# Attention products of a four-layer graph kernel: the masked weights as the stationary operand instead of the moving one

## The chip, the cores and the metric

The kernel runs on one NeuronCore of a Trainium2 chip. Its time is the device time of one execution in microseconds (us). The engines that matter here are TensorE (PE in the rows; PEld is its loading of stationary operands), VectorE (DVE), ScalarE (ACT), GpSimd (POOL, which here only issues transfers) and SyncE (SP, transfers as well). A TensorE matmul keeps one operand stationary in the array (at most 128 x 128, loaded by a LDWEIGHTS) and streams the other one through it, one column after the other; the sums go to PSUM, 8 banks of 512 float32 per partition.

## The reference, cut to what matters

```python
N, DIN, F, H = 4096, 128, 64, 2
def _L0_gnn_ref(x, adj, kernels, att_kernels):
    conv = jnp.einsum('nd,hdf->hnf', x, kernels)
    a_self = jnp.einsum('hnf,hf->hn', conv, att_kernels[:, :F])
    a_neigh = jnp.einsum('hnf,hf->hn', conv, att_kernels[:, F:])
    scores = jax.nn.elu(a_self[:, :, None] + a_neigh[:, None, :], alpha=1.0)
    mask = jnp.exp(adj * NEG_BIG) * NEG_BIG
    p = jax.nn.softmax(scores + mask[None, :, :], axis=-1)
    out = jnp.einsum('hnm,hmf->hnf', p, conv)
    return out.transpose(1, 0, 2).reshape(N, H * F)
x = _layernorm(x + _L0_gnn_ref(x, adj, L0_gnn_kernels, L0_gnn_att_kernels), axis=-1)
x = _layernorm(x + _L1_gnn_ref(x, adj), axis=-1)       # adj.T @ x over the column sums of adj
x = _layernorm(x + _L2_gnn_ref(x, adj, L2_gnn_weight), axis=-1)   # x @ w_self + adj @ x @ w_agg
x = _layernorm(x + _L3_gnn_ref(x, adj, L3_gnn_weight, L3_gnn_self_weight), axis=-1)
```

x is 4096 x 128 in float32, adj 4096 x 4096 of zeros and ones. The change is in the first layer, in the product of p with conv for both heads.

## The kernel before

The first layer is cut into 128 units. A unit is one head, one of two blocks of 2048 rows of the result (BLOCKS), and one tile u of 128 neighbours. For a unit, ScalarE computes the exponentials of 128 neighbours x 2048 rows into `ering` (line 662, and line 659 for the part that is masked in PSUM), VectorE clips them with a floor into `xring` (line 943, `raw`) and multiplies the part that isn't masked yet by the mask (line 953, `weights`), and TensorE adds the product with the features into four PSUM banks (lines 474 to 485, `weigh`). `xring` has four buffers; VectorE may fill one when `pv_done` says that TensorE has read it. `convx` holds for each neighbour and head the 64 features and a column of ones, scaled, so that row 65 of the product becomes the sum of the weights, by which the result is divided later.

In `weigh` the 128 x 65 piece of `convx` is stationary and 512 columns of `xring` move, once for each of four rounds r, into bank 4 + r. The result is transposed: 65 partitions, one column for each row of the block. A float32 matmul appears in the trace as two records, two passes, each with its own load.

TensorE masks ahead: before the `weigh` of unit n it does the `mask` of unit n + 4 (AHEAD), lines 464 and 468: two matmuls of 512 columns in one unit, four in the next, by turns. The first six units have no mask of this kind, and the last four `weigh`s have no mask ahead of them.

The units of one block and head that lie together form a segment; there are six (16, 32, 16 units in each block), with the bounds STARTS and STOPS. At the end of a segment ScalarE copies the four banks to `oT` (`sums`, line 674, 65 x 512 each). TensorE transposes `oT` back by 16 transposes of 128 columns (`back`, line 494; four in each of four units, from two units after the end on, BACK_AT), and ScalarE copies four transposes at a time from bank 3 to `att` or `att_part` (`take`, line 685, 128 x 260, TAKE_AT). VectorE then adds the parts, divides and adds to x (`finish`, lines 1011 to 1024), and normalises. After the last segment nothing else of the layer is left to hide this: `back` stands between the first matmuls of the second layer (`members`, line 511, which for 16 of 32 node tiles need only the first block, normalised long before), and the two waits for `parts1_ready` 3 and 4 hold TensorE until x of the second block's two groups of eight tiles is normalised and split into halves.

All orders are written out by hand, and every wait is a semaphore in the code.

Of the kernel before, what the change touches and what calls it, by code (L numbers as in the profile page):

```python
# [21 lines left out]
def build(nc, x, adj, att_w, att_v, w2, w3, w3_self, out):  # L22
# [6 lines left out]
    P = 128  # L29
# [4 lines left out]
    GT = 4  # L34
    GW = GT * P
    NG = NT // GT
    BLOCKS = 2
    BT = NT // BLOCKS
# [25 lines left out]

    BACK_AT, TAKE_AT, FINISH_AT, SCALE_AT = 2, 6, 10, 9
    STATS_AT, NORMALISE_AT, LOW_AT = (15, 23), (25, 33), (30, 39)
# [12 lines left out]
    with ctx:  # L79
# [15 lines left out]
        eap = sb("eap", [P, HEADS, PW // P, P], bf16)  # L95
        oT = sb("oT", [FX, BW])
        att = sb("att", [P, BT, FX])
# [117 lines left out]
        acc_copied = sem("acc_copied")  # L215
        back_made = sem("back_made")
        back_taken = sem("back_taken")
        added = sem("added")
# [174 lines left out]
        def _(pe):  # L393
# [78 lines left out]
            def weigh(n):  # L472

                b, h, u = unit(n)
                pe.wait_ge(p_made, n + 1)
                if n in STARTS[:2]:
                    pe.wait_ge(conv_scaled, h + 1)
                for r in range(ROUNDS):
                    if n and n in STARTS:
                        pe.wait_ge(acc_copied, ROUNDS * (STARTS.index(n) - 1) + r + 1)  # L480
                    last = nc.tensor.matmul(ps[0:FX, 4 + r, :], convx[:, u, h, :],  # L481
                                            xring[:, n % XB, r * GW:(r + 1) * GW],
                                            start=n in STARTS, stop=n + 1 in STOPS)
                    if n + 1 in STOPS and r < ROUNDS - 1:
                        last.then_inc(acc_done, 1)
                last.then_inc(pv_done, 1)

            def back(g, r, bank):

                pe.wait_ge(acc_copied, ROUNDS * g + r + 1)  # L490
                if bank == 3 and g + r:
                    pe.wait_ge(back_taken, ROUNDS * g + r)
                for i in range(GT):
                    last = nc.tensor.transpose(ps[:, bank, i * P:i * P + FX],  # L494
                                               oT[:, (r * GT + i) * P:(r * GT + i + 1) * P], ident_f[0:FX, 0:FX])
                last.then_inc(back_made, 1)

            for n in range(UNITS):
                if n + AHEAD < UNITS:
                    mask(n + AHEAD)  # L500
                for g in range(SEGMENTS - 1):
                    if 0 <= n - STOPS[g] - BACK_AT < ROUNDS:
                        back(g, n - STOPS[g] - BACK_AT, 3)
                weigh(n)
# [27 lines left out]
            pe.wait_ge(parts1_ready, 2)  # L532
            pe.wait_ge(back_taken, ROUNDS * (SEGMENTS - 1))
            for r in range(ROUNDS):
                members(0, 2 * r, 2 * r + 2)
                back(SEGMENTS - 1, r, 4 + r)
            members(0, 2 * ROUNDS, BT).then_inc(l1_begun, 1)
            pe.wait_ge(l1_loaded[1], 16)
            pe.wait_ge(back_taken, ROUNDS * SEGMENTS)
            pe.sem_inc(passed, 1)  # L540
# [89 lines left out]
        def _(act):  # L630
# [34 lines left out]
            def sums(g):  # L665

                if g:
                    act.wait_ge(back_made, ROUNDS * g)
                for r in range(ROUNDS):
                    if r < ROUNDS - 1:  # L670
                        act.wait_ge(acc_done, (ROUNDS - 1) * g + r + 1)
                    else:
                        act.wait_ge(pv_done, STOPS[g])
                    nc.scalar.activation(oT[:, r * GW:(r + 1) * GW], ps[0:FX, 4 + r, :], ACT.Copy
                                         ).then_inc(acc_copied, 1)

            def take(g, r, bank):


                b, k = divmod(g, len(WIDTHS))  # L680
                act.wait_ge(back_made, ROUNDS * g + r + 1)
                if r == 0 and g > 1:
                    act.wait_ge(added, FREED[g])
                into = att if k else att_part
                nc.scalar.activation(into[:, r * GT:(r + 1) * GT, :],
                                     ps[:, bank, :].rearrange("p (i c) -> p i c", c=P)[:, :, 0:FX],
                                     ACT.Copy).then_inc(back_taken, 1)

# [41 lines left out]
            for n in range(UNITS):  # L730
# [4 lines left out]
                for g in range(SEGMENTS - 1):  # L735
                    if n == STOPS[g] + AHEAD - 1:
                        sums(g)
                    if 0 <= n - STOPS[g] - TAKE_AT < ROUNDS:
                        take(g, n - STOPS[g] - TAKE_AT, 3)
                for g in range(BT // LT):  # L740
# [3 lines left out]
            sums(SEGMENTS - 1)  # L744
            for r in range(ROUNDS):
                take(SEGMENTS - 1, r, 4 + r)
            for g in range(BT // LT, NT // LT):
# [68 lines left out]
        def _(dve):  # L816
# [187 lines left out]
            def finish(g, k, t0, t1, base):  # L1004
# [3 lines left out]
                if k == 0:  # L1008
                    dve.wait_ge(back_taken, ROUNDS * g + t1 // GT)
                if parts and k == 0:  # L1010
# [208 lines left out]
```

## Time and profile before

| | us |
|---|---|
| median of 3 runs | 1022.21 |
| all three | 1022.20 to 1022.49 |
| the profiled execution, its own time | 1021.85 |
| its span, first to last instruction | 1019.9 |
| PE busy in the span | 928.6 |
| DVE busy | 665.7 |
| ACT busy | 478.9 |

The first 107 us wait mostly for transfers of adj, which is cast and transposed; the units then run to 603.6 us, the second layer to some 724 us, and two more layers and the end follow. How to read it: a busy TensorE is not TensorE at its peak, since the records of matmuls that overlap are joined; what one matmul costs in a stream is the distance between the starts of two, not its duration. Durations are nanoseconds where "mean ns" or "duration ns" says so, otherwise us.

### The profile page before, as it was taken

The numbers are of one execution on the slowest core, as the hardware profiler recorded it, in microseconds if no ns is written. First come the engines' busy times: TensorE is split into PE (matmuls) and PEld (weight loads), VectorE is DVE, ScalarE is ACT, GpSimd is POOL, SyncE is SP. The second block draws the span as 40 slices with busy tenths as digits, with TensorE's granted clock in tenths as the row PEclk, the third lists the DMA queues.
The fourth block names the chain that finished last, engine by engine and source line by source line (L and its number), as shares of the span: only waits on it lengthen the run. The fifth ranks groups of instructions, "written<-read, shape, count | busy, mean of one in ns | idle before, by whom it ended". The sixth has DMA issues, their size and how long they took to land.

```text
span 1019.9 us, 11000 instructions
## 1 busy us (share of the span) xinstructions
PE 928.6 (91%) x3973; PEld 439.7 (43%) x3973; DVE 665.7 (65%) x1074; ACT 478.9 (47%) x586; POOL 28.0 (3%) x36
## 2 busy tenths in 40 slices
PE   6447799999999999999999998999999999999950
PEld 5112233333333333333333356888655554555530
DVE  5935798999889999999998954654431323001038
ACT  2414677676776776888767623222212122110123
POOL 0000010010000010000000000000000000000000
PEclk9677899999999999999999999999999999999985
DMA  8789499989932889336100001754675764747302
GB/s 137 88 93 132 35 76 88 103 83 64 100 75 50 115 58 64 53 82 174 34 0 1 1 11 44 205 145 123 145 165 108 141 140 107 162 91 160 82 0 83
DMA packets 269643, 92.30 MB, mean 90 GB/s; under 512 B 198880, under 2 KB 269216, under 8 KB 269216
## 3 DMA queue, kind: packets, MB, share of 16 engines
q1 hardware_dynamic: 235904, 74.75, 33.6%
q0 software_dynamic: 33280, 16.78, 23.6%
q8 instruction: 27, 0.44, 0.2%
q10 hardware_dynamic: 416, 0.20, 0.1%
q14 instruction: 16, 0.13, 0.0%
HBM read 89.59 MB, written 18.91 MB: 106 GB/s over the span
## 4 chain that ended last, share of the span: by engine, by line
PE 83%; DMA 10%; DVE 4%; ACT 2%; issue 1%; POOL 0%; DVEq 0%; ACTq 0%; POOLq 0%
PE ps L481 41%; PE ps L568 22%; PE ps L511 9%; DMA adj<-in_adj 7%; PE ps L464 4%; PE ps L468 4%; DMA mring<-adj 2%; PE ps L589 1%; PE ps L590 1%; ACT xn L699 1%; DVE xring L1180 1%; PE ps L578 1%; PE ps L494 1%; DVE xn L1151 1%; ACT ering L802 0%
## 5 line engine op out<-in xcount | busy, mean ns | idle before, releaser
L481 PE MATMUL ps<-xring,convx 128*65 128x512 f32 x1024 | 466.9, 600 | 13.4 <-DVE xring L953 13.4
L943 DVE SCALAR_TENSOR_TENSOR xring<-ea_row,floor_r,ering 128x2048 f32<-128x2048 f32 x128 | 300.3, 2346 | 61.6 <-ACT ering L662 31.9
L481 PEld LDWEIGHTS ps<-xring,convx 128*65 128x65 f32 x1024 | 141.4, 140 | 267.2 <-issue 243.9
L953 DVE TENSOR_TENSOR xring<-xring,mring 128x1024 f32<-128x1024 f32 (+2 forms) x128 | 194.4, 1520 | 0.0
L662 ACT ACTIVATE ering<-ea_row,e_bias,sc 128x1024 f32<-128x1024 f32 (+2 forms) x128 | 188.4, 1473 | 1.9 <-DVE xring L943 1.8
L659 ACT ACTIVATE ering<-ps,e_bias,sc 128x1024 f32<-128x1024 f32 x122 | 120.9, 991 | 135.0 <-PE ps L468 122.9
L511 PE MATMUL ps<-parts_a,stream 128*128 128x257 f16 x1024 | 116.1, 276 | 4.5 <-DVE parts_a L998 4.5
L568 PE MATMUL ps<-stream,ea_row 128*128 128x512 fp8e4 x512 | 113.0, 379 | 0.0
L568 PE MATMUL ps<-stream,parts_a 128*128 128x512 fp8e4 x512 | 113.0, 379 | 0.0
L511 PEld LDWEIGHTS ps<-parts_a,stream 128*128 128x128 fp8e4 x1024 | 100.5, 98 | 19.7 <-issue 5.7
L777 ACT ACTIVATE xring<-ps 128x512 f32<-128x512 f32 x16 | 9.6, 597 | 195.7 <-PE ps L568 195.7
L645 ACT ACTIVATE comp<-mring 128x1024 int16<-128x1024 int16 x61 | 63.8, 1046 | 43.5 <-DMA mring<-adj 43.5
L464 PE MATMUL ps<-comp,ident_big 128*128 128x512 fp8e4 x183 | 60.7, 387 | 25.8 <-ACT ering L662 21.7
L1106 DVE TENSOR_SCALAR convx<-ps 128x512 f32 (+1 forms) x8 | 5.5, 692 | 110.5 <-PE ps L590 110.5
L699 ACT ACTIVATE xn<-xn,shift_n,rstd 128x128 f32<-128x128 f32 (+1 forms) x96 | 39.6, 484 | 75.7 <-DVE shift_n L991 75.7
L568 PEld LDWEIGHTS ps<-stream,parts_a 128*128 128x128 f16 x512 | 50.2, 98 | 57.0
L568 PEld LDWEIGHTS ps<-stream,ea_row 128*128 128x128 f16 x512 | 50.1, 98 | 57.0
L468 PE MATMUL ps<-eap,sel 128*128 128x512 bf16 x183 | 60.8, 387 | 0.0
L998 DVE SCALAR_TENSOR_TENSOR parts_a<-xn,parts_a (+2 forms) x12 | 10.5, 872 | 72.7 <-ACT parts_a L706 72.7
L464 PEld LDWEIGHTS ps<-comp,ident_big 128*128 128x128 bf16 x183 | 17.7, 98 | 82.3 <-issue 82.3
L382 POOL DMA_DIRECT2D adj<-in_adj x32 | 27.8, 874 | 368.0 <-DVE xring L953 294.6
L468 PEld LDWEIGHTS ps<-eap,sel 128*128 128x128 bf16 x183 | 18.2, 99 | 35.6 <-issue 21.9
(130 smaller groups left out, 434.9 us busy)
## 6 DMA issues: line engine op xcount, KB each, us to landing
adj<-in_adj POOLq DMA_DIRECT2D x32, 512.0 KB, 17.3
stream<-adj SPq DMA_DIRECT2D x7, 2048.0 KB, 9.3
ea_row<-a_rows SPq DMA_DIRECT2D x3, 1024.0 KB, 5.1
xn<-in_x SPq DMA_DIRECT2D x4, 512.0 KB, 9.6
stream<-adj SPq DMA_DIRECT2D x2, 1024.0 KB, 5.9
out<-xn SPq DMA_DIRECT2D x8, 256.0 KB, 2.2
mring<-adj SPq DMA_TRANSPOSE x16, 6.0
stream<-adj SPq DMA_TRANSPOSE x16, 9.8
```

Of the source, the lines that this page charges most:

```text
L382: pool.dma_start(rows_out[j], rows_in[j]).then_inc(cast_done[k], 16)
L464: nc.tensor.matmul(ps[:, bank + i, :], ident_big[:], comp_j[:, (n // 2) % CB, cols, n % 2], start=True, stop=False)
L468: last = nc.tensor.matmul(ps[:, bank + i, :], sel[:, b, :], eap_row[:, h, cols], start=False, stop=True)
L481: last = nc.tensor.matmul(ps[0:FX, 4 + r, :], convx[:, u, h, :], xring[:, n % XB, r * GW:(r + 1) * GW], start=n in STARTS, stop=n + 1 in S ...
L511: last = nc.tensor.matmul(ps[:, 4 * slot + e, 0:2 * D + 1], stream[:, slot, t, first:first + 2 * P - 1:2], parts_a[:, t, :], start=t == 0, ...
L568: last = nc.tensor.matmul(ps[:, slot, :], parts[:, t, half * D:(half + 1) * D], stream_j[:, slot, t // 2, :, t % 2], start=t == 0 and half ...
L645: nc.scalar.activation(comp[:, c % CB, :], mask_bits[:, load_of(n) % MS, unit(n)[2] // 2 % LOAD, 0:PW], ACT.Copy, scale=-1.0, bias=float(O ...
L659: nc.scalar.activation(ering[:, n % EB, 0:part], ps[:, bank:bank + part // GW, :].rearrange("p b n -> p (b n)"), ACT.Exp, bias=e_bias[:, h ...
L662: nc.scalar.activation(ering[:, n % EB, part:BW], ea_row[:, h, part:BW], ACT.Exp, bias=e_bias[:, h, u:u + 1], scale=sc[:, h, u:u + 1]).the ...
L699: last = nc.scalar.activation(node, node, ACT.Identity, scale=rstd[:, at + i:at + i + 1], bias=shift_n[:, at + i:at + i + 1])
L943: nc.vector.scalar_tensor_tensor(out=xring[:, n % XB, :], in0=ea_row[:, h, :], scalar=floor_r[:, h, u:u + 1], in1=ering[:, n % EB, :], op0 ...
L953: nc.vector.tensor_tensor(rest, rest, mask_j[:, load_of(n) % MS, u // 2 % LOAD, part:BW, n % 2], ALU.mult).then_inc(p_made, 1)
```

## The change

For each round, four matmuls take the place of one: each has a 128 x 128 block of `xring` stationary and the 65 columns of `convx` moving, so the result has the rows of the block on the partitions and 65 columns, as `att` wants it. Four such results lie next to each other in a bank (260 of 512 columns). `oT`, `back` and `take` go, with the semaphores `back_made` and `back_taken`; `sums` now copies from the four banks to `att` or `att_part` directly, at the place in ScalarE's order at which it copied to `oT` before.

```diff
             def weigh(n):
...
                 for r in range(ROUNDS):
                     if n and n in STARTS:
                         pe.wait_ge(acc_copied, ROUNDS * (STARTS.index(n) - 1) + r + 1)
-                    last = nc.tensor.matmul(ps[0:FX, 4 + r, :], convx[:, u, h, :],
-                                            xring[:, n % XB, r * GW:(r + 1) * GW],
-                                            start=n in STARTS, stop=n + 1 in STOPS)
+                    for i in range(GT):
+                        first = (r * GT + i) * P
+                        last = nc.tensor.matmul(ps[:, 4 + r, i * FX:(i + 1) * FX],
+                                                xring[:, n % XB, first:first + P], convx[:, u, h, :],
+                                                start=n in STARTS and i == 0, stop=n + 1 in STOPS,
+                                                skip_group_check=True)
...
-                for g in range(SEGMENTS - 1):
-                    if 0 <= n - STOPS[g] - BACK_AT < ROUNDS:
-                        back(g, n - STOPS[g] - BACK_AT, 3)
                 weigh(n)
...
-            pe.wait_ge(back_taken, ROUNDS * (SEGMENTS - 1))
-            for r in range(ROUNDS):
-                members(0, 2 * r, 2 * r + 2)
-                back(SEGMENTS - 1, r, 4 + r)
-            members(0, 2 * ROUNDS, BT).then_inc(l1_begun, 1)
+            members(0, 0, BT).then_inc(l1_begun, 1)
             pe.wait_ge(l1_loaded[1], 16)
-            pe.wait_ge(back_taken, ROUNDS * SEGMENTS)
+            pe.wait_ge(acc_copied, ROUNDS * SEGMENTS)
...
             def sums(g):
-                if g:
-                    act.wait_ge(back_made, ROUNDS * g)
+                b, k = divmod(g, len(WIDTHS))
+                if g > 1:
+                    act.wait_ge(added, FREED[g])
+                into = att if k else att_part
                 for r in range(ROUNDS):
...
-                    nc.scalar.activation(oT[:, r * GW:(r + 1) * GW], ps[0:FX, 4 + r, :], ACT.Copy
+                    nc.scalar.activation(into[:, r * GT:(r + 1) * GT, :],
+                                         ps[:, 4 + r, 0:GT * FX].rearrange("p (i c) -> p i c", c=FX), ACT.Copy
                                          ).then_inc(acc_copied, 1)
...
                 if k == 0:
-                    dve.wait_ge(back_taken, ROUNDS * g + t1 // GT)
+                    dve.wait_ge(acc_copied, ROUNDS * g + t1 // GT)
```

TensorE's order after the end of the first segment, before the change; 481 is `weigh`, 464 and 468 the mask, 494 a transpose back, and x says how many stand in a row:

```order
L468 MATMUL ps<-eap,sel 128x512 x2
L481 MATMUL ps<-xring,convx 65x512 x4
L464 MATMUL ps<-comp,ident_big 128x512
L468 MATMUL ps<-eap,sel 128x512
L481 MATMUL ps<-xring,convx 65x512 x4
L464 MATMUL ps<-comp,ident_big 128x512 x2
L468 MATMUL ps<-eap,sel 128x512 x2
L494 MATMUL ps<-ident_f,oT 128x65 x4
L481 MATMUL ps<-xring,convx 65x512 x4
```

The same place after the change, where `weigh` is line 480 and the mask is lines 461 and 465:

```order
L465 MATMUL ps<-eap,sel 128x512 x2
L480 MATMUL ps<-convx,xring 128x65 x16
L461 MATMUL ps<-comp,ident_big 128x512
L465 MATMUL ps<-eap,sel 128x512
L480 MATMUL ps<-convx,xring 128x65 x16
L461 MATMUL ps<-comp,ident_big 128x512 x2
L465 MATMUL ps<-eap,sel 128x512 x2
L480 MATMUL ps<-convx,xring 128x65 x16
```

Four matmuls of 512 columns have become sixteen of 65, the masks stand where they stood, and the four transposes are gone.

ScalarE's order at the end of the last segment before (674 copies the sums to `oT`, 685 copies them to `att` after the transposes, 699 normalises):

```order
L659 ACTIVATE ering<-ps,e_bias,sc 128x512
L662 ACTIVATE ering<-ea_row,e_bias,sc 128x1536
L674 ACTIVATE oT<-ps 65x512 x4
L685 ACTIVATE att<-ps 128x260 x4
L699 ACTIVATE xn<-xn,shift_n,rstd 128x128 x8
```

and after the change, where the lines of the exponentials are 642 and 645:

```order
L642 ACTIVATE ering<-ps,e_bias,sc 128x512
L645 ACTIVATE ering<-ea_row,e_bias,sc 128x1536
L659 ACTIVATE att<-ps 128x260 x4
L673 ACTIVATE xn<-xn,shift_n,rstd 128x128 x8
```

One copy of each bank is left of two, and it is the one that VectorE's `finish` waits for.

## Rows read from the trace of the kernel before

**Rows 1.** The page's first part: busy us, share of the span, instructions.

```profile
PE 928.6 (91%) x3973; PEld 439.7 (43%) x3973; DVE 665.7 (65%) x1074; ACT 478.9 (47%) x586; POOL 28.0 (3%) x36
```

**Rows 2.** TensorE's waits: line, waited for, us in total, times, longest.

```profile
PE ps L464 <- ACT ering L662: 21.7, 2, 16.1
PE ps L481 <- DVE xring L953: 13.4, 2, 11.5
PE ps L511 <- DVE parts_a L998: 4.5, 2, 3.5
```

**Rows 3.** Chain that ended last, 144 to 172 us: start, us, what.

```profile
145.16 3.43 PE ps L481 x8
148.60 0.22 PE ps L464
148.81 0.21 PE ps L468
149.03 3.43 PE ps L481 x8
...
153.33 0.24 PE ps L494 x4
...
166.34 3.44 PE ps L481 x8
```

**Rows 4.** Loads by line and shape: columns are busy us, mean ns, idle before.

```profile
L481 PEld LDWEIGHTS ps<-xring,convx 128*65 128x65 f32 x1024 | 141.4, 140 | 267.2 <-issue 243.9 <-DVE xring L953 2.4 <-ACT oT L674 1.7
L589 PEld LDWEIGHTS ps<-xring 128*128 128x128 f32 x128 | 20.5, 191 | 4.0 <-ACT xring L780 2.0
L494 PEld LDWEIGHTS ps<-ident_f,oT 65*128 65x128 f32 x96 | 9.7, 142 | 3.9
```

**Rows 5.** Timeline of the loads, 757.6 to 760 us: start, us, engine, line.

```profile
758.23 0.30 PEld L590 LDWEIGHTS ps<-xring 128*128 128x128 f32 x2
...
759.79 0.21 PEld L568 LDWEIGHTS ps<-stream,ea_row 128*128 128x128 f16 x2
```

**Rows 6.** Timeline of the loads, 24.5 to 32 us.

```profile
24.82 0.30 PEld L415 LDWEIGHTS ps<-stream 128*128 128x128 f32 x2
...
26.73 0.29 PEld L436 LDWEIGHTS ps<-m_diag,ones_f 4*128 4x128 f32 x2 [0.76 <-issue]
```

**Rows 7.** Timeline of TensorE, 108 to 118 us.

```profile
108.83 5.01 PE L481 MATMUL ps<-xring,convx 128*65 128x512 f32 x8
113.67 0.38 PE L464 MATMUL ps<-comp,ident_big 128*128 128x512 fp8e4 x1
...
116.17 2.36 PE L481 MATMUL ps<-xring,convx 128*65 128x512 f32 x5 [1.90 <-DVE xring L953]
```

**Rows 8.** Stretches: us, busy us of PE, PEld, DVE, ACT, POOL, PEclk, DMA share.

```profile
108.83:111.39 2.56, 2.56 (x5) 0.69 (x4) 2.56 (x2) 2.56 (x4) 0.00 (x0) 0.50 0.00 0
116.17:603.56 487.39, 487.39 (x1374) 169.61 (x1375) 450.88 (x305) 345.75 (x347) 20.78 (x24) 1.00 0.59 65
630.68:634.10 3.42, 3.42 (x17) 2.44 (x18) 0.06 (x1) 0.00 (x0) 0.00 (x0) 0.53 0.02 5
```

**Rows 9.** Timeline of all engines, 601 to 632 us.

```profile
602.05 0.59 ACT L674 ACTIVATE oT<-ps 65x512 f32<-65x512 f32 x1 [0.20 <-PE ps L481]
...
603.56 1.05 PE L511 MATMUL ps<-parts_a,stream 128*128 128x257 f16 x8
...
606.03 0.39 ACT L685 ACTIVATE att<-ps 128x260 f32<-128x260 f32 x1 [0.74 <-PE ps L494]
...
606.45 0.70 DVE L1011 TENSOR_TENSOR att<-att,att_part 128x520 f32<-128x520 f32 x1 [9.69 <-ACT att L685]
...
608.10 10.80 PE L511 MATMUL ps<-parts_a,stream 128*128 128x257 f16 x96
...
619.96 7.25 PE L511 MATMUL ps<-parts_a,stream 128*128 128x257 f16 x64 [1.07 <-DVE parts_a L998]
...
630.68 1.67 PE L511 MATMUL ps<-parts_a,stream 128*128 128x257 f16 x7 [3.47 <-DVE parts_a L998]
```

More of the change, by code:

```diff
@@ L63, in build @@
     NORM = 6 + 3 * NEWTON
-    BACK_AT, TAKE_AT, FINISH_AT, SCALE_AT = 2, 6, 10, 9
+    FINISH_AT, SCALE_AT = 10, 9
     STATS_AT, NORMALISE_AT, LOW_AT = (15, 23), (25, 33), (30, 39)
@@ L95, in build @@
         eap = sb("eap", [P, HEADS, PW // P, P], bf16)
-        oT = sb("oT", [FX, BW])
         att = sb("att", [P, BT, FX])
@@ L215, in build @@
         acc_copied = sem("acc_copied")
-        back_made = sem("back_made")
-        back_taken = sem("back_taken")
         added = sem("added")
@@ L486, in weigh @@
                 last.then_inc(pv_done, 1)
[L488 to L496, printed above, removed]
             for n in range(UNITS):
@@ L673, in sums @@
                         act.wait_ge(pv_done, STOPS[g])
-                    nc.scalar.activation(oT[:, r * GW:(r + 1) * GW], ps[0:FX, 4 + r, :], ACT.Copy
+                    nc.scalar.activation(into[:, r * GT:(r + 1) * GT, :],
+                                         ps[:, 4 + r, 0:GT * FX].rearrange("p (i c) -> p i c", c=FX), ACT.Copy
                                          ).then_inc(acc_copied, 1)
[L677 to L687, printed above, removed]
             def normalise(chain, steps, normed, nth, high, parts, t0, tiles, piece=None, at=0):
@@ L737, in _ @@
                         sums(g)
-                    if 0 <= n - STOPS[g] - TAKE_AT < ROUNDS:
-                        take(g, n - STOPS[g] - TAKE_AT, 3)
                 for g in range(BT // LT):
@@ L744, in _ @@
             sums(SEGMENTS - 1)
-            for r in range(ROUNDS):
-                take(SEGMENTS - 1, r, 4 + r)
             for g in range(BT // LT, NT // LT):
```

## Prediction, made before the changed kernel ran

> **What bounds the kernel now.** I read the page's first part, then TensorE's waits, then the chain that ended last, then the stretches. TensorE is busy for 91% of the span [rows 1]; the reader is to see in its waits that the long ones belong to the start, where transfers are late, and that only 4.5 us of waits follow in the second layer [rows 2]. Inside the units the chain is TensorE alone: the eight records of a `weigh` follow each other, then the mask, then the next `weigh` [rows 3]. From 116.17 to 603.56 us TensorE is busy for all of 487.39 us, at the full granted clock of 1.00 (2.4 GHz), while VectorE is busy for 450.88 and ScalarE for 345.75 [rows 8]. So each unit from number 9 on (the one that starts at 116.17 [rows 7]) costs what TensorE's own queue costs, and what the change does to that queue counts in full, up or down, until VectorE would be next, some 36 us below.
>
> **The product itself.** Before, a `weigh` is 8 passes in 3.43 us, 429 ns for one [rows 3]; that is 0.838 ns for a column of 512. After, it is 32 passes, each with a load of 128 columns of float32 and 65 columns of streaming. Streaming alone would be 65 x 0.838 = 54 ns for a pass, 1.7 us in all, half of today. The load decides. Loads of this form exist already: lines 589 and 590 load 128 x 128 float32 blocks, 191 ns a record against 140 for the 65 columns of `weigh` [rows 4], so 63 more columns cost 51 ns, 0.81 ns each, and 128 cost about 104 before fixed parts. In the stream of these products the loads start every 111.5 ns: from 758.23 to 759.79 us there are 14 [rows 5]. Their 128 streamed columns need only 107 ns, so the 111.5 is already the load's own pace: a load, the hand-over to the array, the next load. At 65 columns nothing in this shortens.
>
> So a `weigh` after the change, with a mask ahead of it, is 31 x 111.5 ns = 3.457 us plus the last pass's streaming, 54 + 2 = 0.056: 3.513 us. Its first load hides under the last mask matmul (two of these take 0.43 us, so 215 ns each [rows 3]), and the mask's first load under the last pass. Against 8 x 429 = 3.432 it is 0.081 us more. Units 9 to 123 are 115 of this kind: +9.3 us. The last four have no mask ahead: 32 x 111.5 = 3.568, +0.136 each, +0.5. Together **+9.8 us**.
>
> The bounds: two float32 loads of 128 columns that nothing holds back start 0.30 - 0.19 and 0.29 - 0.18 us apart [rows 6] (what two take, less one load's record [rows 4]), near 108 ns, with 512 columns of streaming beside them in one case and 4 in the other. I take 108.5 as the lower end. The upper end comes from the transposes of line 494: 16 take 0.98 us (below), 61 ns each, for 65 columns of streaming (54) and a load whose record (142 ns [rows 4]) is as long as that of a 65-column float32 load, so a body of about 54: 7 ns above the body. With 107 + 7 = 114 a pass, the upper end. One ns more or less on a pass is 31 x 115 + 32 x 4 = 3693 ns, 3.7 us: -11 us for 108.5, +9 for 114. I take 111.5, as it is the same form of load in a stream.
>
> The Trainium skill, in "TensorE: Matmul & The Clock Gate", section "LDWEIGHTS (loading the stationary operand)", gives a load the time of its columns over 1.2 GHz, 106.7 ns for 128; by it as the pace of a pass the sum above would be some 18 us lower. The trace disagrees by the 5 ns of the stream of line 590.
>
> **The transposes.** From the start of one `weigh` to the next it is 3.87 us where the mask has two matmuls (149.03 - 145.16) and 3.43 + 4 x 0.215 = 4.30 where it has four, so four units take 16.34 us. In the four units after a segment's end, from 149.03 to 166.34, it is 17.31 [rows 3]: 0.97 us for 16 transposes, 61 ns each. Five segments: **-4.9 us**. TensorE's queue is the path here, so nothing hid them. The copies of `sums` become shorter (0.39 against 0.59 us [rows 9]) and `take` goes, which frees ScalarE by some 14 us in all; it has 140 us of room, so nothing comes of it. The wait for `added` that moves into `sums` asks for steps of VectorE that end some 30 units earlier, or, in the last segment, at unit 124, before the last products; nothing queues behind it. At a segment's start TensorE needs each bank copied: the copy of bank 4 + r follows its round by 0.2 us and is over in 0.39, while the next `weigh` reaches the bank three rounds and a mask later. Cost 0.
>
> **The start.** Unit 8 runs at 108.83 us with the granted clock at 0.50 (1.2 GHz) [rows 8], ends at 113.67, and unit 9 waits until 116.17 for VectorE [rows 7]. At that level 32 passes take up to 2 x 3.57 = 7.1 us, so it would end at up to 116.0, and with the mask behind it at 116.4 to 116.8: 0 to 0.6 us late. I take **+0.2**.
>
> **The end of the layer.** The first group's `finish` starts at 606.45, right after the second `take` (606.03 + 0.39) [rows 9]. After the change it waits for the second `sums` copy instead. That one starts at 602.05, 1.51 us before the last `weigh` ends at 603.56 [rows 9]; with rounds of 8 x 111.5 = 0.892 us instead of 0.858, 1.58 before, and takes 0.39. So `finish` starts 1.2 us before the end of the units instead of 2.9 after: 4.1 us earlier. VectorE is idle there (9.69 us [rows 9]). The chain behind it (add, divide, normalise, split, twice) is serial and held TensorE at 619.96 and at 630.68 [rows 9]. TensorE loses 16 transposes there, 1.0 us, and its wait of 1.1: it would be ready for the last group at 603.56 + 21.3, and the group comes at 630.68 - 4.1, later still. So the gain is the chain's **-4.1 us**, not the transposes'. Then the clock: after the idle time of 3.47 us the clock stands at 0.53 from 630.68 to 634.10 [rows 8], 16 matmuls in 3.4 us instead of 1.7. With about 1.8 us of idle time left, I expect it to stay up, as it did over the 1.90 us before 116.17 (1.00 from there on [rows 7, 8]): **-1.7**, or 0.
>
> **Sum.** 9.8 - 4.9 + 0.2 - 4.1 - 1.7 = -0.7 us on the profiled execution's 1021.85 us, 1021.15. That one is 0.36 below the median of the runs, 1022.21, which makes 1021.5.
>
> **The rivals.**
>
> *The clock.* With the new form the array streams columns for half the time of a `weigh` and only waits for loads in the other half. No stretch of this trace is like that for long, so it can't say which level it is granted. After the idle time ahead of unit 8 the clock was at 1.2 GHz and rose under full streaming. If it stays down, a unit costs twice 4.15 us: 119 units, +494, near 1515 us. For it: the stretch is new. Against it: instructions follow each other without a gap. 0.10. That it rises late or drops at times is a milder case: each unit at the low level costs 4.15 us, five of them +20, 1042 us. 0.06. This is the mechanism that ends on the slow side, and it decides from the first unit or two on.
>
> *Loads in series with the streaming.* Then a pass is 111.5 + 54, and 3693 passes cost +199: 1220 us. The same page of the Trainium skill, in "The mechanism" of its part on packing small matmuls, says that a load overlaps a running matmul only where their row groups differ, and here all rows are used. Against it stands the stream of line 590: a load of over 104 ns and 107 ns of streaming every 111.5, both on all 128 rows [rows 5]. 0.04.
>
> *VectorE becomes the bound*, if loads of this form come faster than any in the trace, under some 97 ns a pass: then 450.88 instead of 487.39 us in the stretch [rows 8], -36.5, and the end's -5.8: near 980. No float32 load of 128 columns does so here. 0.03.
>
> *The stream of more instructions.* 64 instead of 16 instructions in each `weigh` could starve the queue, one in 56 ns. Line 511 keeps one in 55 (a load and a matmul, 96 of each in 10.8 us [rows 9]) without a gap, so I price it at 0 and keep it at 0.03 with +10 to +40.
>
> **How the numbers follow.** The forecast's mechanism has 0.74: a pass between 108.5 and 114 ns gives 1010 to 1031, and with the end's 5.8 us not gained 1037. The range adds the skill's figure below and the late clock above: 1003 to 1045, which holds about 0.8. A measurement of this kernel can tell 0.2% (2 us) from no change. Of the 0.74, 0.28 lie below 1020.2, 0.22 within and 0.24 above; VectorE's case adds 0.03 to faster, the others 0.23 to slower. Faster 0.31, same 0.22, slower 0.47: the centre is no change, but the unknowns weigh on the slow side.
>
> **What would show it.** Starts of loads of line 480 every 111 to 112 ns; from unit to unit 3.95 and 4.38 us by turns instead of 3.87 and 4.30; the granted clock at 1.00 in the units; no records of transposes in the layer's units; the units' end about 5 us later than 603.56; the first `finish` 1.2 us before that end; a shorter wait before the last group, and no low clock after it. It is wrong if the clock column shows less than 1.00 after unit 10, if VectorE's waits for TensorE vanish, or if the loads start further apart than 114 ns.

## The result, and the profile after

The changed kernel takes 1024.79 us, median of 20 runs, against 1022.35 for the kernel before in the same series: a ratio of 1.005 (95% interval 1.0031 to 1.0069). It is slower, by 2.4 us between the medians; the ratio is larger than theirs (1.0024) because it goes by all the runs, whose means are 1027.49 and 1022.36. But the median hides what the list of runs shows: eleven of the 20 lie between 1023.2 and 1024.9, nine between 1030.5 and 1032.8, and none between. The kernel before has no such groups (1020.6 to 1023.8). The ratios below leave out a run that is over 1.5% above the fastest of its kernel, one each in three of them.

The profiled execution is one of the first group: 1024.40 us, span 1022.5, against 1021.85 and 1019.9 before. Its page (the first part; then PEclk, the granted clock of TensorE in tenths in 40 equal slices of the span; then the two costliest groups; the rows of before are [rows 1, 4]):

```profile
PE 945.5 (92%) x6888; PEld 777.0 (76%) x6949; DVE 666.5 (65%) x1074; ACT 467.3 (46%) x562; POOL 28.0 (3%) x36
...
PEclk9555799999999999999999999999999999999985
...
L480 PEld LDWEIGHTS ps<-convx,xring 128*128 128x128 f32 x4096 | 501.2, 201 | 34.3 <-issue 13.6
L480 PE MATMUL ps<-convx,xring 128*128 128x65 f32 x4096 | 495.0, 282 | 14.6 <-DVE xring L923 14.6
```

There are 4096 passes where there were 1024, and loads that fill 76% of the span instead of 43%. In the slices 2 to 5, from some 25 to 125 us, the clock reads 5, 5, 5, 7, where the kernel before had 6, 7, 7, 8:

```profile
PEclk9677899999999999999999999999999999999985
```

The chain in the middle of the units, which answers to [rows 3]:

```profile
144.19 3.52 PE ps L480 x32
...
148.58 3.52 PE ps L480 x32
...
152.53 3.52 PE ps L480 x32
```

A `weigh` is 3.52 us instead of 3.43, and from one to the next it is 4.39 and 3.95 us by turns instead of 4.30 and 3.87. No transposes stand behind a segment any more: 148 to 165 us was such a place. The stretches and the end of the layer, which answer to [rows 8, 9] (us, then busy us of PE, PEld, DVE, ACT, POOL, then PEclk, DMA share and GB/s; then the timeline):

```profile
131.75:611.75 480.00, 477.13 (x3990) 451.05 (x4044) 437.38 (x300) 327.22 (x319) 18.80 (x22) 1.00 0.53 65
634.70:638.10 3.40, 3.29 (x30) 2.94 (x31) 0.16 (x1) 0.00 (x0) 0.00 (x0) 1.00 0.00 0
```

```profile
610.17 0.39 ACT L659 ACTIVATE att<-ps 128x260 f32<-128x260 f32 x1 [0.45 <-PE ps L480]
610.59 0.70 DVE L981 TENSOR_TENSOR att<-att,att_part 128x520 f32<-128x520 f32 x1 [6.45 <-ACT att L659]
...
611.75 21.43 PE L498 MATMUL ps<-parts_a,stream 128*128 128x257 f16 x192
634.81 5.36 PE L498 MATMUL ps<-parts_a,stream 128*128 128x257 f16 x47 [1.63 <-DVE parts_a L968]
```

`finish` starts 1.16 us before the units end (611.75), TensorE no longer waits ahead of the third group, its wait ahead of the last is 1.63 us instead of 3.47, and the clock stays at 1.00 behind it. All of this is as forecast. What isn't is the start. TensorE in units 6, 8, 9 and 10:

```profile
98.02 4.58 PE L480 MATMUL ps<-convx,xring 128*128 128x65 f32 x32
...
107.25 3.68 PE L480 MATMUL ps<-convx,xring 128*128 128x65 f32 x32
...
114.48 7.09 PE L480 MATMUL ps<-convx,xring 128*128 128x65 f32 x32 [3.11 <-DVE xring L923]
...
123.07 4.03 PE L480 MATMUL ps<-convx,xring 128*128 128x65 f32 x32
```

The granted clock in two stretches between (after the busy times: PEclk, then DMA share and GB/s):

```profile
28.30:99.80 71.50, 49.30 (x216) 45.91 (x220) 45.45 (x29) 26.65 (x21) 5.19 (x6) 0.50 0.87 103
...
113.60:123.75 10.15, 9.05 (x39) 8.34 (x41) 10.15 (x6) 3.65 (x4) 1.73 (x2) 0.50 0.75 39
```

It is at its lower level from 28.2 to 99.9 us. Unit 8, at 107.25, is at the full clock and quick; TensorE then waits 3.11 us for VectorE, the clock falls at 113.6 and comes back only at 123.8. Unit 9 takes 7.09 us for its product, almost all of it at 1.2 GHz. Before the change units 9, 10 and 11 were at the full clock. The first two products show the difference most plainly, here before and then after:

```profile
42.01 9.44 PE L481 MATMUL ps<-xring,convx 128*65 128x512 f32 x16 [11.53 <-DVE xring L953]
```

```profile
40.96 13.89 PE L480 MATMUL ps<-convx,xring 128*128 128x65 f32 x64 [11.53 <-DVE xring L923]
```

Both follow the same idle time. The clock of the old form rose at 46.8 us, 4.8 us into its stream; that of the new form did not rise in 13.9 us of passes without a gap.

Unit 12 of the kernel before, from which the table counts:

```profile
128.68 3.60 PE L481 MATMUL ps<-xring,convx 128*65 128x512 f32 x8
```

Taken apart, the 2.55 us between the two profiled executions are:

| stretch | before | after | difference | forecast |
|---|---|---|---|---|
| to the start of unit 12 | 128.68 | 131.75 | +3.07 | +0.4 |
| unit 12 to the end of the units | 474.88 | 480.00 | +5.12 | +4.7 |
| end of the units to the last group | 27.12 | 23.06 | -4.06 | -4.1 |
| all behind it | | | -1.58 | -1.7 |

(The forecast's column is its own sum, with 0.2 for the start and 0.25 for the products of units 9 to 11 in the first row, and the rest of 9.8 - 4.9 in the second.) One row is far off, the first, and the second group of runs isn't in the table at all. The first row also hides part of the loss: unit 9 started 1.7 us earlier than before (114.48 against 116.17; the last transfer ahead of it in the chain ended 1.7 us earlier too, and no run shows why), and from there to unit 12 it took 17.27 us instead of 12.51. Less the 0.25 of the products, the low clock cost 4.5 us there. The runs below ask what made both.

### The profile page after: what moved, and what is told of

It reads as the page before. It is cut to its first block, busy times and chain, and to the rows that moved or that the text cites. A ratio compares the mean times of both kernels' runs of the same rounds, so it can differ in the third digit from the quotient of the medians.

```text
span 1022.5 us, 16842 instructions
## 1 busy us (share of the span) xinstructions
PE 945.5 (92%) x6888; PEld 777.0 (76%) x6949; DVE 666.5 (65%) x1074; ACT 467.3 (46%) x562; POOL 28.0 (3%) x36
## 4 chain that ended last, share of the span: by engine, by line
PE 82%; DMA 9%; DVE 4%; ACT 2%; issue 1%; POOL 0%; DVEq 0%; ACTq 0%; POOLq 0%
PE ps L480 41%; PE ps L551 22%; PE ps L498 9%; DMA adj<-in_adj 7%; PE ps L461 4%; PE ps L465 3%; DMA mring<-adj 3%; PE ps L572 1%; PE ps L573 1%; ACT xn L673 1%; DVE xring L1150 1%; PE ps L561 1%; DVE xn L1121 1%; ACT ering L772 0%; POOL adj L379 0%
## 5 line engine op out<-in xcount | busy, mean ns | idle before, releaser
L480 PEld LDWEIGHTS ps<-convx,xring 128*128 128x128 f32 x4096 | 501.2, 201 | 34.3 <-issue 13.6
L480 PE MATMUL ps<-convx,xring 128*128 128x65 f32 x4096 | 495.0, 282 | 14.6 <-DVE xring L923 14.6
L645 ACT ACTIVATE ering<-ea_row,e_bias,sc 128x1024 f32<-128x1024 f32 (+2 forms) x128 | 188.5, 1474 | 1.9 <-DVE xring L913 1.8
L498 PE MATMUL ps<-parts_a,stream 128*128 128x257 f16 x1024 | 113.7, 274 | 1.6 <-DVE parts_a L968 1.6
L551 PE MATMUL ps<-stream,ea_row 128*128 128x512 fp8e4 x512 | 113.0, 380 | 0.0
L551 PE MATMUL ps<-stream,parts_a 128*128 128x512 fp8e4 x512 | 113.0, 380 | 0.0
L465 PE MATMUL ps<-eap,sel 128*128 128x512 bf16 x122 | 47.8, 392 | 3.9 <-issue 0.9
L461 PEld LDWEIGHTS ps<-comp,ident_big 128*128 128x128 bf16 x183 | 22.7, 138 | 9.7 <-issue 9.7
```

The costliest lines, as they stand in the source:

```text
L461: nc.tensor.matmul(ps[:, bank + i, :], ident_big[:], comp_j[:, (n // 2) % CB, cols, n % 2], start=True, stop=False)
L465: last = nc.tensor.matmul(ps[:, bank + i, :], sel[:, b, :], eap_row[:, h, cols], start=False, stop=True)
L480: last = nc.tensor.matmul(ps[:, 4 + r, i * FX:(i + 1) * FX], xring[:, n % XB, first:first + P], convx[:, u, h, :], start=n in STARTS and i ...
L498: last = nc.tensor.matmul(ps[:, 4 * slot + e, 0:2 * D + 1], stream[:, slot, t, first:first + 2 * P - 1:2], parts_a[:, t, :], start=t == 0, ...
L551: last = nc.tensor.matmul(ps[:, slot, :], parts[:, t, half * D:(half + 1) * D], stream_j[:, slot, t // 2, :, t % 2], start=t == 0 and half ...
L645: nc.scalar.activation(ering[:, n % EB, part:BW], ea_row[:, h, part:BW], ACT.Exp, bias=e_bias[:, h, u:u + 1], scale=sc[:, h, u:u + 1]).the ...
```

## The experiments

The theory: the change costs TensorE its clock in the start, since a pass now streams 65 columns and waits for its load the rest of the time, and this does not bring the clock up as the old stream did. The rivals: transfers that land at other times, and a load that is not what sets the pace. Each ratio below is to the kernel before, run in the same series (medians 1021.70 to 1022.12 us).

**The changed kernel once more, and its second group.** No edit.

> The changed kernel once more. Theory (clock): the whole difference from the forecast lies before unit 12. The granted clock is at 1.2 GHz over most of the units 2 to 9, since the new form streams columns for only half the time; the times fall into two groups, near 1024 and near 1031 us, and the group is set by how many of the units 9 to 11 run at 1.2 GHz (about 4.1 us each). From unit 12 on a pass takes 111.5 ns and two units 8.33 us in either group. Rival (transfers): the groups differ by how late the transposed masks of adj land; then the first product of unit 8 would start later in the slow group, at the same clock.

It took 1032.78 us, median of 4 (1031.59 to 1032.96), all in the second group, and so was its profile. TensorE in the same place:

```profile
98.23 6.92 PE L480 MATMUL ps<-convx,xring 128*128 128x65 f32 x32
...
105.80 6.92 PE L480 MATMUL ps<-convx,xring 128*128 128x65 f32 x32
...
114.23 6.92 PE L480 MATMUL ps<-convx,xring 128*128 128x65 f32 x32
...
121.80 6.92 PE L480 MATMUL ps<-convx,xring 128*128 128x65 f32 x32
...
130.23 2.02 PE L480 MATMUL ps<-convx,xring 128*128 128x65 f32 x14
```

The units 6 to 9 run back to back at 1.2 GHz; the clock rises at 130.9. Two units take 16.0 us (130.23 - 114.23) instead of 8.33, so one at the low clock costs 3.8 us more. Unit 12 starts at 138.9 instead of 131.75: 7.2 us, the distance of the groups. From there to the end of the units both profiles take 480.00 us. Unit 8 did start later in this one (114.23 against 107.25), which the rival of the transfers had named, but TensorE doesn't wait for one there: the product of unit 7 ends as the mask begins. It is late because units 6 and 7 were slow.

**128 columns instead of 65.** Each pass streams the 64 columns 1 to 64 of `convx` twice; the first feature of each head is left wrong by it. (In this and the next two experiments further lines, not shown, fit the copies of `sums` to the form; in the next two VectorE also presets what is left out, once.)

```diff
-                        last = nc.tensor.matmul(ps[:, 4 + r, i * FX:(i + 1) * FX],
-                                                xring[:, n % XB, first:first + P], convx[:, u, h, :],
+                        last = nc.tensor.matmul(ps[:, 4 + r, i * P:(i + 1) * P].rearrange("p (a c) -> p a c", a=2),
+                                                xring[:, n % XB, first:first + P],
+                                                convx[:, u, h, 1:FX].unsqueeze(1).broadcast_to([P, 2, F]),
...
```

> The changed kernel, but each pass streams 128 columns (64 columns of convx twice) instead of 65, so the first feature of each head comes out wrong and the rest as before. If the load of 128 float32 columns sets the pace, the extra streaming costs nothing: two units take 8.33 us + 2 x 0.05 (the last pass is 53 ns longer), so +6 us over 119 units at most. If streaming share decides the clock, it rises in the start as before the change, units 9 to 11 run at 2.4 GHz and there is one group of times: about 1020.5 to 1021 + 6 = 1026 to 1027, with none near 1031. Rival (load not the bound): a pass would take 165 ns, +190 us. Rival (clock not tied to streaming): units 9 to 11 still run at 1.2 GHz in part of the runs, 1030 to 1038 us.

1024.71 us, median of 12, from 1023.94 to 1026.85 in one group; ratio 1.0028 (1.0018 to 1.0038). The chain, and then three stretches:

```profile
300.50 3.57 PE ps L480 x32
...
304.93 3.57 PE ps L480 x32
```

```profile
20.00:60.00 40.00, 20.59 (x136) 17.53 (x135) 30.27 (x43) 16.92 (x14) 3.46 (x4) 0.79 0.80 88
60.00:100.00 40.00, 22.75 (x166) 21.22 (x169) 20.62 (x11) 11.02 (x10) 1.73 (x2) 0.79 0.94 127
100.00:130.00 30.00, 23.79 (x169) 21.57 (x171) 25.95 (x20) 19.70 (x18) 3.46 (x4) 0.89 0.53 36
```

Nearly twice the streaming costs 0.05 us a `weigh`, the longer last pass: the load sets the pace. And the clock is at 0.79 in the first two stretches, where it was 0.61 and 0.50 in the run above (and 0.71 and 0.78 in the kernel before):

```profile
20.00:60.00 40.00, 24.80 (x120) 22.03 (x119) 30.52 (x44) 16.91 (x14) 3.46 (x4) 0.61 0.78 89
60.00:100.00 40.00, 29.95 (x131) 27.62 (x133) 20.28 (x11) 11.01 (x10) 1.73 (x2) 0.50 0.91 122
```

With its 6 us of longer last passes this kernel is still as fast as the changed one and has no second group in 12 runs, where the changed kernel had 9 of 20. The first two products, after the same idle time as in the changed kernel, show it in one row:

```profile
41.02 9.58 PE L480 MATMUL ps<-convx,xring 128*128 128x128 f32 x64 [11.54 <-DVE xring L924]
```

The clock rose at 45.6 us, and the 64 passes took 9.58 us instead of 13.89. More streaming in the same passes gives the clock back. It does not keep it through the wait: after 2.50 us of idle time ahead of unit 9 (113.0) the clock fell at 113.9, but it was back after 3.4 us, where the changed kernel took 10.2.

**33 columns instead of 65**, the other direction; 32 of the 64 features of each head are left out.

```diff
-                        last = nc.tensor.matmul(ps[:, 4 + r, i * FX:(i + 1) * FX],
-                                                xring[:, n % XB, first:first + P], convx[:, u, h, :],
+                        last = nc.tensor.matmul(ps[:, 4 + r, i * FX + F // 2:(i + 1) * FX],
+                                                xring[:, n % XB, first:first + P], convx[:, u, h, F // 2:FX],
...
```

> The changed kernel streaming 33 columns a pass instead of 65, the other 32 features of the first layer left out. If the load sets the pace, a pass stays at 111.5 ns and two units at 8.33 - 0.05 us. If streaming share decides when the clock rises, it now rises later than in any run of the changed kernel, or not at all in the units: beyond 1031 us, up to 1500. If not, two groups at 1023 and 1031.

1474.2 us, median of 4 (1473.3 to 1476.1). The stretches over the units, and in the second layer:

```profile
60.00:1060.00 1000.00, 976.40 (x4309) 910.80 (x4369) 488.02 (x326) 354.61 (x344) 22.47 (x26) 0.50 0.31 37
...
1068.00:1078.00 10.00, 10.00 (x93) 8.82 (x91) 7.16 (x32) 4.22 (x9) 0.00 (x0) 1.00 0.38 107
```

The clock stays at 1.2 GHz for these 1000 us, to the end of the units, though TensorE has an instruction in work for 976 of them, and rises 4 us into the second layer, whose matmuls stream 257 columns each. Less streaming made the kernel 44% slower. This is the rival "the clock stays down" of the forecast, in full, one step away from the changed kernel. The pace at the full clock can't be read here; at 1.2 GHz 32 passes take 6.67 us against 6.72 with 65 columns in the chain of the second group's profile, so at that level too the load sets the pace:

```profile
306.61 6.67 PE ps L480 x32
```

**Half of each load.** 64 instead of 128 columns of `xring` are loaded in a pass, 65 stream as before; half of the rows of the first layer are left out.

```diff
-                        last = nc.tensor.matmul(ps[:, 4 + r, i * FX:(i + 1) * FX],
-                                                xring[:, n % XB, first:first + P], convx[:, u, h, :],
+                        last = nc.tensor.matmul(ps[0:P // 2, 4 + r, i * FX:(i + 1) * FX],
+                                                xring[:, n % XB, first:first + P // 2], convx[:, u, h, :],
...
```

> The changed kernel with 64 instead of 128 columns of xring loaded in each pass, streaming 65 as before, so half of the rows of the first layer are left out. If the load sets the pace, a pass takes 58 to 62 ns instead of 111.5; TensorE then needs 2.6 us for a unit and VectorE becomes the bound: 3.8 to 3.95 us for a unit, 975 to 990 us in all, and the clock rises in the start, as streaming fills the passes. If a pass costs 111.5 ns for another reason (issue, writing PSUM), nothing changes: 1024 or 1031.

977.73 us, median of 2; ratio 0.9565 (0.9548 to 0.9582). One unit in the timeline, and a stretch:

```profile
303.77 1.94 PEld L480 LDWEIGHTS ps<-convx,xring 128*64 128x64 f32 x32 [1.98 <-DVE xring L925]
303.77 2.08 PE L480 MATMUL ps<-convx,xring 128*64 128x65 f32 x32 [1.49 <-DVE xring L925]
```

```profile
130.00:560.00 430.00, 322.78 (x3940) 247.78 (x3939) 430.00 (x297) 322.50 (x315) 18.69 (x22) 0.98 0.63 72
```

32 loads take 1.94 us with the last record's 0.14 in it, so they start every 58 ns: (1.94 - 0.14) / 31. The load's columns are the price of a pass, 58 ns for 64 and 111.5 for 128. VectorE is then busy for all of 430 us and bounds the kernel at 3.81 us a unit (3610 / 32 products in the 430 us). This is where the forecast's rival "VectorE becomes the bound" lies, 44 us below; it needs the shorter load. The clock bears on the theory too: the same 65 columns, now in half the time, brought it up at 45.3 us, 3.2 us after the first product began (42.1), where the changed kernel's ran 13.9 us without that.

**The transposes put back.** The changed kernel with 16 transposes of `ident_f` behind each of five segments, read by nobody.

```diff
+                if any(0 <= n - STOPS[g] - 2 < ROUNDS for g in range(SEGMENTS - 1)):
+                    for i in range(GT):
+                        nc.tensor.transpose(ps[:, 3, i * P:i * P + FX], ident_f[0:FX, :], ident_f[0:FX, 0:FX])
                 weigh(n)
```

> The changed kernel with 16 transposes of ident_f put back at the old places after five segments, read by nobody. If the old ones stood on TensorE's path, the four units behind a segment's end take 17.6 to 17.7 us instead of 16.66, and the units' end comes 4.9 us later than without, at the same clock in the start. If something else hid them, nothing changes.

```profile
161.21 3.52 PE ps L480 x32
...
165.60 0.24 PE ps L493 x4
165.84 3.57 PE ps L480 x32
...
170.09 3.57 PE ps L480 x32
...
174.78 3.24 PE ps L480 x29
```

The distances are 4.63, 4.25 and 4.69 us where they were 4.39 and 3.95: 0.24 to 0.30 for four transposes. They stood on the path. From unit 12 to the last product it is 486.0 us instead of 480.0, +6.0 for the 80 transposes, where 4.9 was expected: the first load of the next `weigh` no longer hides under a mask matmul (3.57 instead of 3.52 us, twenty times). The two runs, 1033.05 and 1039.18 us, say less than that, since in the profiled one the clock fell in a wait of 4.02 us ahead of unit 9 and was low until 140.4 us, through the units 9, 10 and 11.

**VectorE's 5 us moved**, in the changed kernel. In the code as it stands VectorE scales head 1 and makes its exact parts at unit 9, between two waits of TensorE; at unit 8 it would otherwise wait for transfers.

```diff
-    FINISH_AT, SCALE_AT = 10, 9
+    FINISH_AT, SCALE_AT = 10, 8
```

> The changed kernel with VectorE's scaling of head 1 and its exact parts (5 us) at unit 8 instead of 9, so in its wait for transfers; TensorE then does not wait 3.1 us for VectorE ahead of unit 9. Clock theory: the wait was what dropped the clock at unit 9 in the profiled run. Less than 1 us of wait is left; unit 9 starts 3 to 5 us earlier. 1017 to 1020 us in the fast group; a slow group is left where the clock is still down at unit 8. Rival (transfers bound unit 12's mask anyway): no change.

1017.37 us, median of 12, from 1015.9 to 1031.2; ratio 0.9974 (0.9953 to 0.9995). Seven runs are below 1018, four between 1022 and 1024.4, one at 1031.2. The profile, one of the seven, has unit 9 at 111.08 with no wait ahead of it. The groups stay: this takes away a wait, not what keeps the clock down. That is different from run to run for the same code: up to that point the two kernels do the same, yet in this profile the clock rose at 57 us, in unit 2, and in the two of the changed kernel it did not. What decides it no run shows.

**Filling matmuls.** First 24 matmuls of 256 columns of bf16 into bank 3, which the change has freed: 16 ahead of unit 8's product and 8 ahead of unit 9's.

```diff
+                for _ in range({8: 16, 9: 8}.get(n, 0)):
+                    nc.tensor.matmul(ps[:, 3, 0:BLOCKS * P], ident_big[:], sel[:].rearrange("p b n -> p (b n)"),
+                                     start=True, stop=True)
                 weigh(n)
```

> The changed kernel with 16 matmuls of 256 bf16 columns into an unused bank ahead of unit 8's product and 8 ahead of unit 9's, all in time that TensorE spends waiting for VectorE. Clock theory: the clock rises to 2.4 GHz before unit 9 and stays: 4 us less than the fast group and no slow group, 1020 to 1021 us. Rival (transfers or anything else in the start): 24 matmuls more change nothing, two groups at 1024 and 1031, or 2 to 4 us more.

1024.73 us, median of 12, ratio 1.001 (0.9988 to 1.0031): five runs at 1018.7 to 1020.3, six at 1024.1 to 1028.0, one at 1043.5. The forecast of one group failed. In the profile, one of the middle, units 4 to 7 had run at 1.2 GHz and unit 8's product started at 116.2: the filling brought the clock up (at 114.6), but too late, when unit 8 was already 9 us behind that of the first group. So the next kernel has 16 such matmuls behind the mask ahead of unit 4's product, and 40 ahead of the mask that waits for transfers at unit 8, once without and once with VectorE's move.

```diff
+            def filler():
...
             for n in range(UNITS):
+                for _ in range({8: 40}.get(n, 0)):
+                    filler()
                 if n + AHEAD < UNITS:
                     mask(n + AHEAD)
+                for _ in range({4: 16}.get(n, 0)):
+                    filler()
                 weigh(n)
```

Without VectorE's move:

> The changed kernel with the 56 filling matmuls alone; VectorE's 5 us stay at unit 9. Clock theory: unit 8 starts near 106 to 107 at 2.4 GHz in all runs, so no run near 1031; the wait of 3 us ahead of unit 9 is left and may drop the clock once for one or two units: 1019 to 1025 us. Rival: without VectorE's move the slow group near 1031 is back.

1024.79 us, median of 12, ratio 1.0033 (1.0014 to 1.0053): nine runs from 1022.3 to 1026.0, two near 1032 and one at 1041.9. In the profile unit 8 starts at 106.7 at the full clock, the wait ahead of unit 9 drops it at 112.5, and it is back at 122.7. So in this run one cause is gone and the other left. That no run would be near 1031 was wrong: in three of the twelve the filling did not keep the loss away, and none of those was profiled.

With VectorE's move:

> The changed kernel with VectorE's 5 us at unit 8 and with matmuls of 256 bf16 columns into an unused bank: 16 behind the mask ahead of unit 4's product, and 40 between unit 7's product and the mask that waits for transfers. Clock theory: the clock rises around 84 us and is still at 2.4 GHz when unit 8 starts near 106; one group of times, 1014 to 1017 us, and unit 12 no later than 124 us. Rival (the groups come from transfers): the slow group stays, some runs above 1021.

1016.36 us, median of 6 (1015.01 to 1018.75), one group, as far as six runs can say: of the kernel with VectorE's move alone five of twelve runs were above 1022, of that with the filling alone three above 1031; ratio 0.9947 (0.9934 to 0.9959). TensorE in the same place:

```profile
98.22 3.68 PE L480 MATMUL ps<-convx,xring 128*128 128x65 f32 x32
101.74 4.53 PE L489 MATMUL ps<-sel,ident_big 128*128 128x256 bf16 x40
...
107.05 3.68 PE L480 MATMUL ps<-convx,xring 128*128 128x65 f32 x32
...
111.00 3.68 PE L480 MATMUL ps<-convx,xring 128*128 128x65 f32 x32
```

The clock rises at 85.1 us and holds through the wait, which is filled, and through all units; unit 12 starts at 123.7. This is 8 us before the changed kernel's and 5 before the old one's.

**The same for the kernel before**, to see what the form of the product is worth with the start made equal.

> The kernel before with the same two additions. Its clock rises by itself, so the 56 matmuls bring only the few us of 1.2 GHz around units 4, 8 and 9. By the forecast's sum (products +9.8, transposes -4.9, end -5.8) the kernel before should be within 1.5 us of the changed one once the start is the same: 1014 to 1019 us. If the products' form costs more than that sum, it is faster than the changed one by over 3 us.

> The kernel before with VectorE's 5 us at unit 8 and nothing else. Unit 9 then needs no wait (1.9 us before) and the rest is as it was: 1019 to 1021 us. With the 56 filling matmuls it was 1018.12.

With both additions it takes 1018.12 us (median of 5, 1017.71 to 1019.79; ratio 0.9965, 0.9952 to 0.9978), with VectorE's move alone 1017.58 (median of 5, 1016.92 to 1020.44; ratio 0.9967, 0.9952 to 0.9983). The filling brings its times nothing: it starts unit 12 1.4 us earlier (124.67 against 126.09), but in the profiled run the clock fell before the last group and did not in that of the move alone. The move alone brought 4.5 us and not the 1 to 3 that were expected; in its profile the units end 2.6 us earlier, and the clock didn't fall before the last group although TensorE waited 3.46 us there:

```profile
628.09 8.13 PE L511 MATMUL ps<-parts_a,stream 128*128 128x257 f16 x72 [3.46 <-DVE parts_a L998]
```

```profile
626.00:632.00 6.00, 3.91 (x36) 3.48 (x37) 1.43 (x2) 0.85 (x2) 0.00 (x0) 1.00 0.01 3
```

The changed kernel with both additions, the fastest of those that compute the whole result, is 1.8 us ahead of the old one with both and 1.2 ahead of it with the move alone; the intervals of the ratios overlap, so the sign of that gain is likely and not shown.

The profiles say what it is made of. Unit 12 and the start of the last group, in the changed kernel and then in the old one, each with both additions:

```profile
123.72 3.68 PE L480 MATMUL ps<-convx,xring 128*128 128x65 f32 x32
...
626.78 13.45 PE L506 MATMUL ps<-parts_a,stream 128*128 128x257 f16 x120 [1.64 <-DVE parts_a L976]
```

```profile
124.67 3.60 PE L481 MATMUL ps<-xring,convx 128*65 128x512 f32 x8
...
626.66 13.56 PE L519 MATMUL ps<-parts_a,stream 128*128 128x257 f16 x106 [3.46 <-DVE parts_a L1006]
```

From unit 12 to the last group the changed form takes 503.06 us and the old one 501.99, 1.07 us less; in the first pair of profiles it was the same (+5.12 - 4.06 in the table). So the product's form and what follows from it in the layer are not a gain. The changed kernel is ahead in this pair by 0.95 us in the start and by the clock behind the last wait (1.6 us), which fell in two of the three profiles of the old form.

## Why the prediction was wrong, point by point

- **The product, +9.8 us.** Right: 3.52 us a `weigh` where 3.513 was worked out, 4.39 and 3.95 from one to the next where 4.38 and 3.95 were. The load of 128 columns sets the pace; 128 columns of streaming left it at 3.57, and half the load brought a pass to 58 ns.
- **The transposes, -4.9.** Right within some tenths: units 12 to 127 took 5.12 us more with both terms in it, forecast 4.7. Putting transposes back showed that they stand on the path.
- **The end of the layer, -4.1.** Right, -4.06: `finish` 1.16 us ahead of the units' end, forecast 1.2.
- **The clock behind it, -1.7.** The size was right (-1.58). Its reason, the shorter wait, isn't shown: in the old kernel with VectorE's move the clock held over a wait of 3.46 us, and in the two other profiles of the old form it didn't. Against a run of the old kernel in which it holds, this gain isn't there.
- **The start, +0.2 us.** This step failed, and with it the first section's premise that each unit from number 9 on runs at the full clock. It assumed that unit 8 would be at the low clock and slow, within TensorE's spare time, and that from unit 9 on the clock would be up as before. It measured about +2.8 us in the first group of runs (4.5 of low clock, less the 1.7 by which unit 9 happened to start earlier), where the clock fell in the wait ahead of unit 9 and stayed down through it, and about +10 in the second, where it had not come up since 28.5 us. Unit 8, the one that was to be slow, was at the full clock in the first. That falls under the rival "it rises late or drops at times", which had a chance of 0.06 and should have been the likeliest case: it happened in both profiled runs of the changed kernel, and its second group is there in 9 runs of 20. Its price was near: 4.15 us a unit against 3.8 measured. The sign that the forecast had set for it, a clock below 1.00 after unit 10, showed in neither profile: in both the clock came back within unit 10, and the loss lay before.
- **The error in the reasoning.** The forecast noted that no stretch of the old trace streamed half of the time, and then gave the old behaviour of the clock most of the chance. The trace of before has its rises at 46.8, 60.5, 87.8, 111.7 and 633.9 us, each under a stream of the old `weigh` or of matmuls of 257 columns, and the new form is neither. What was unknown there had a large price on one side only.
- **The other rivals.** Loads in series with the streaming: ruled out by 111.5 ns a pass, so the sentence of the Trainium skill ("TensorE: Matmul & The Clock Gate", "The mechanism") by which a load overlaps a running matmul only where their row groups differ does not hold for these passes. VectorE as the bound: reached at 977.73 us with half the load, not by this change. Starving the queue: no gaps in 32 passes of 3.52 us.

The forecast of 1021.5 us was 3.3 below the median: 2.6 of it is the start in the first group, 0.5 the products of the units, and the rest, some 0.2, what the other terms and the distance of a profiled run from its median leave. It forecast no change, and the kernel is slower. That it lies no further off is in part luck: eleven runs of 20 fell into the first group, whose median is 1024.26; that of the second is 1031.47.

## What to carry to other kernels

Count what TensorE's form of work does to its own clock, not only to its time: a form that costs nearly the same at 2.4 GHz can stay at 1.2 for many units when it follows idle time, and then every unit costs nearly double. Where a float32 block of 128 columns becomes the stationary operand, price a pass by the larger of load and streaming; up to 128 columns of streaming the load won here, so a narrower stream gained nothing and cost the clock. And when a kernel's runs fall into groups, profile one of each before explaining the median.

## What the runs showed of the hardware that was not expected

- A clock that stays at 1.2 GHz for 1000 us with TensorE busy for 976 of them: 128 x 128 float32 loads with 33 columns of streaming each, 1474 us in all against 1024.7 with 128 columns. With 65 columns it came up, when it did, within 2 us behind a mask of four wide matmuls (at 99.9, 123.8 and 130.9 us in the two profiles of the changed kernel), and once the waits were over it held to the end of the units in every profile.
- More streaming for the same load costs nothing: 128 columns instead of 65, +0.05 us in 3.52.
- Filling matmuls that nobody reads, in time spent waiting, together with VectorE's move, gave six runs in one group (1015.0 to 1018.8 us) where either alone left several. That the groups are gone is likely and, with six runs, not shown.
- Moving 5 us of VectorE's work by one unit, into its own waiting time, gave the old kernel 4.5 us, where the change was forecast to give 0.7. In the profile 2.6 of it are the earlier end of the units, and 1.7 the clock that didn't fall ahead of the last group.
- The idle time that the clock outlasts is not the same each time: it fell in waits of 3.11 us (changed kernel), 3.19 (with the filling) and 3.46 and 3.47 (two profiles of the old form), and just after one of 2.50 (128 columns); it held over 3.46 us once, and over waits of 1.6 to 1.9 us each time.
